# Gathering each chunk of edges once into a ring in three of four graph layers

## The chip, the cores and the metric

The kernel runs on one core of a Trainium2 chip. The metric is the device time of one execution in microseconds, lower is better. The engines named below are PE (matrix products and transposes), PEld (its weight loads), DVE (vector), ACT (scalar functions), POOL (here the issuer of indirect gathers) and SP (the issuer of plain DMAs). Each runs its own program in order, and semaphores order them against each other.

## The reference, cut to what matters

There are 6250 nodes of 128 features and 100000 edges `src -> dst`, sorted by `dst`. Four residual layers follow each other; each one normalizes the rows, and then reads for every edge the row of its source node and reduces it into the destination node:

```
h = max(layernorm(x), 0);  x = x + GAT(h)      # softmax over 8 heads
h = max(layernorm(x), 0);  x = x + GCN(h)      # agg = segment_sum(x[src], dst)
h = max(layernorm(x), 0);  x = x + PNA(h)      # mean, std, min, max of m over the edges of dst
h = max(layernorm(x), 0);  x = x + GATv2(h)    # e = leaky_relu(x_l[src] + x_r[dst]) @ att, softmax
```

## The kernel before, in words

The sorted edges are cut into 782 chunks of 128 edges, and the nodes into 49 tiles of 128. A step is one pair of chunk and node tile; a chunk whose edges end in two tiles makes two steps, so there are 830 real steps, padded to 832. Eight steps are a group, which makes 104 groups. `build_steps` finds the steps, the source indices of each (`src_idx`, one column a step) and the rows of masks that the passes read; at its end it multiplies the two output weights of the PNA layer into one (`WF`).

Then come four passes over the steps, with a stretch between two that normalizes and makes the next table: `gat_pass` (names `e_`), `gat_to_gcn`, `sum_pass` (`s_`, the GCN sum), `gcn_to_pna`, `moments_pass` (`m_`, PNA), `pna_to_gatv2`, `gatv2_pass` (`v_`). Each is a Block: its engines meet at a barrier, and behind each stands a further Block in which SP clears the semaphores of the stage (`Semaphores.clear`, L172 to L176).

In each pass POOL issues 832 indirect gathers (`gather_step`, L843), one a step, each of 128 rows of a table in HBM, straight into the step's buffer `G`. A gather of a group waits until the buffer's old content is used: the sum pass has two groups of buffers and waits for the products of group k-2 (`mm_done`), the others have four (`pair_done` in the moments pass, `rh_done` in GATv2).

- In the sum pass PE multiplies a one-hot matrix `S` (made by DVE) with the step's 131 columns of `G` (L1774): 128 features, a column of ones, and two columns from which the index of each node's last edge is read later. ACT copies the latter two per group (L1730).
- In the moments pass PE transposes `G` (`turn`, L1949), DVE runs two scans over the group for minimum and maximum (L1933), PE turns the results back, ACT copies them, SP stores them to HBM (L1851, four stores of 256 KB a group) and loads a mask per group (L1843); PE also sums rows and squares (L1974, L1975), and DVE adds these up (L1917).
- In GATv2 SP loads a row of node numbers per group (`v_LR`, L1403) and three small masks (L1406). ACT makes `v_ST` from the row (L1426); PE gets the destinations' rows with it (L1595) and adds the transposed sources (`turn`, L1605). A score, softmax weights, weighted rows (`v_RH`, L1446), sums (L1642) and DVE's additions (L1551) follow. The transposes of the group's first half stand in PE's program two groups ahead of its sums.

SP's programs in these passes are loops over four groups.

## Time and profile before

| | us |
|---|---|
| median of 3 runs | 4851.42 (4849.71 to 4853.84) |
| profiled execution | 4856.34 |
| its span in the trace | 4854.5 |
| PE busy | 3344.1 (69%) |
| POOL busy | 3361.6 (69%) |
| DVE busy | 3192.1 (66%) |
| ACT busy | 2438.8 (50%) |

The profile takes one execution. Its page groups instructions by line, engine and operation, with their busy time, the mean of one, and the idle time of the engine ahead of them with what ended it. "issue" there is idle time for which no wait is seen. The granted TensorE clock over the span was 0.728 of full speed. No engine is busy all the time, and since the passes differ in what they wait for, each is read by itself.

### The profile page before, as it was taken

How to read it: one execution, taken by the hardware profiler on the slowest of the kernel's cores; microseconds unless marked ns; L12 is line 12 of the kernel's file. 1: busy time of each engine (PE TensorE's matmuls, PEld its weight loads, DVE VectorE, ACT ScalarE, POOL GpSimd, SP SyncE). 2: the span in 40 equal slices, each digit the busy share in tenths (PEclk: the TensorE clock that was granted, in tenths of full speed). 3: DMA queues.
4: the chain of work that ended last, by engine and by line, in shares of the span. 5: the costliest groups of instructions: out<-in, count | busy, mean ns of one | idle time of the engine just before them, and what ended most of it. 6: DMA issues, size and time to landing. Idle time of an engine off the chain costs nothing. (4 is left out here: it accounts for less than half of the span.)

```text
span 4854.5 us, 93740 instructions
## 1 busy us (share of the span) xinstructions
PE 3344.1 (69%) x21392; PEld 2884.2 (59%) x21393; DVE 3192.1 (66%) x8151; ACT 2438.8 (50%) x5530; POOL 3361.6 (69%) x3552
## 2 busy tenths in 40 slices
PE   4888888887433333333567777777696888888886
PEld 2666666666333333333456667666664777777775
DVE  5888888887533333333577777777665666776767
ACT  4666666664200000000467777777635566666664
POOL 4777777774677777777577777777523777777773
PEclk8555555555755555655789999999898788888887
DMA  5333333331122222212356666666522333333332
GB/s 121 87 86 86 86 85 86 86 85 44 51 52 52 52 52 51 52 52 52 92 170 184 181 185 184 184 182 185 154 72 40 75 79 79 79 80 79 81 77 71
DMA packets 367934, 464.86 MB, mean 96 GB/s; under 512 B 104804, under 2 KB 271191, under 8 KB 367828
## 3 DMA queue, kind: packets, MB, share of 16 engines
q0 software_dynamic: 109184, 229.49, 20.9%
q1 hardware_dynamic: 253364, 232.62, 15.7%
q10 hardware_dynamic: 5280, 1.58, 0.2%
q8 instruction: 36, 0.59, 0.1%
q14 instruction: 70, 0.57, 0.0%
HBM read 330.15 MB, written 134.06 MB: 96 GB/s over the span
## 5 line engine op out<-in xcount | busy, mean ns | idle before, releaser
L843 POOL DMA_INDIRECT e_G<-dr_tab,src_idx x832 | 810.4, 974 | 277.0 <-issue 253.4
L843 POOL DMA_INDIRECT v_G<-dr_tab,src_idx x832 | 793.2, 953 | 265.1 <-issue 247.1
L843 POOL DMA_INDIRECT s_G<-dr_tab,src_idx x832 | 788.3, 947 | 271.1 <-issue 266.0
L843 POOL DMA_INDIRECT m_G<-dr_tab,src_idx x832 | 787.1, 946 | 265.4 <-issue 247.4
L1774 PE MATMUL s_OUT<-s_G,s_S 128*128 128x131 f32 x1664 | 395.1, 430 | 681.5 <-DMA s_G<-dr_tab,src_idx 653.9
L1774 PEld LDWEIGHTS s_OUT<-s_G,s_S 128*128 128x128 f32 x1664 | 366.5, 330 | 709.9 <-DMA s_G<-dr_tab,src_idx 675.6
L1743 DVE TENSOR_TENSOR ACC<-ACC,s_OUT 128x131 f32 x832 | 242.6, 292 | 673.4 <-PE s_OUT L1774 569.6
L1730 ACT COPY s_G<-s_ends 128x16 f32 (+1 forms) x104 | 21.7, 209 | 1026.4 <-PE s_OUT L1774 1006.9
L1246 PE MATMUL e_OUT<-e_RH,e_S 128*128 128x144 f32 x1664 | 512.4, 477 | 1.9 <-DVE e_RH L1132 1.9
L1917 DVE TENSOR_TENSOR ACC<-ACC,m_OUT 128x256 f32 x832 | 347.3, 417 | 224.4 <-PE m_OUT L1975 125.1
L1246 PEld LDWEIGHTS e_OUT<-e_RH,e_S 128*128 128x128 f32 x1664 | 405.5, 327 | 35.1 <-DVE e_RH L1132 18.2
L1974 PE MATMUL m_OUT<-m_G,m_S 128*128 128x128 f32 x1664 | 343.1, 289 | 42.6 <-DVE ACC L1917 42.2
L1551 DVE SCALAR_TENSOR_TENSOR ACC<-ACC,v_R,v_OUT 128x129 f32 x832 | 287.4, 345 | 82.6 <-PE v_OUT L1642 0.7
L1880 ACT COPY m_XB<-m_BK 128x512 f32<-128x512 f32 x416 | 226.8, 588 | 207.4 <-PE m_BK L1958 203.7
L1975 PE MATMUL m_OUT<-m_SQ,m_S 128*128 128x128 f32 x1664 | 330.6, 281 | 0.0
L1949 PE MATMUL m_GT<-eye,m_G 128*128 128x128 f32 x832 | 135.3, 315 | 264.1 <-DMA m_G<-dr_tab,src_idx 217.3
L1642 PE MATMUL v_OUT<-v_RH,v_S 128*128 128x129 f32 x1664 | 308.7, 341 | 0.9 <-DVE ACC L1551 0.8
L1158 DVE TENSOR_TENSOR ACC<-ACC,e_OUT 128x144 f32 x832 | 252.7, 304 | 84.5 <-PE e_OUT L1246 1.4
L1974 PEld LDWEIGHTS m_OUT<-m_G,m_S 128*128 128x128 f32 x1664 | 263.8, 200 | 66.7 <-DVE ACC L1917 59.7
L1431 ACT COPY v_NXS<-v_NX 128x512 f32<-128x512 f32 x208 | 120.2, 578 | 311.6 <-PE v_NX L1595 308.7
L1949 PEld LDWEIGHTS m_GT<-eye,m_G 128*128 128x128 f32 x832 | 106.4, 160 | 283.2 <-DMA m_G<-dr_tab,src_idx 197.6
L1006 ACT ACTIVATE e_APART<-iota_row,e_LOC 128x128 bf16<-128x128 f32 x832 | 264.1, 388 | 19.4 <-ACT e_LOC L1002 18.9
(353 smaller groups left out, 8274.8 us busy)
## 6 DMA issues: line engine op xcount, KB each, us to landing
dr_ends<-m_XB SPq DMA_DIRECT2D x416, 256.0 KB, 3.3
e_LR<-dr_row_loc SPq DMA_DIRECT2D x104, 256.0 KB
m_MS<-dr_row_start SPq DMA_DIRECT2D x104, 256.0 KB
v_LR<-dr_row_loc SPq DMA_DIRECT2D x104, 256.0 KB
e_G<-dr_tab,src_idx POOLq DMA_INDIRECT x832
s_G<-dr_tab,src_idx POOLq DMA_INDIRECT x832
m_G<-dr_tab,src_idx POOLq DMA_INDIRECT x832
v_G<-dr_tab,src_idx POOLq DMA_INDIRECT x832
```

The lines of the kernel that those rows point to most:

```text
L843: pool.indirect_dma_start(out=out, out_offset=None, in_=table, in_offset=bass.IndirectOffsetOnAxis(ap=g["src_idx"][:, step:step + 1], axis ...
L1006: ins = nc.scalar.activation(APART[:, s, :], g["iota_row"][:], ACT.Square, bias=LOC[:, b, s:s + 1], scale=-1.0)
L1158: V.tensor_tensor(dst, dst, OUT[:, s // 3, (s % 3) * AC:(s % 3 + 1) * AC], ALU.add).then_inc(acc_done, 1)
L1246: nc.tensor.matmul(OUT[:, s // 3, (s % 3) * AC:(s % 3 + 1) * AC], S[:, b % 2, s, :], RH[:, b % 2, s, :], start=True, stop=True).then_inc(m ...
L1551: V.scalar_tensor_tensor(dst, dst, R[:, b % 2, s:s + 1], OUT[:, s // 3, (s % 3) * AC:(s % 3 + 1) * AC], ALU.mult, ALU.add).then_inc(acc_do ...
L1642: nc.tensor.matmul(OUT[:, s // 3, (s % 3) * AC:(s % 3 + 1) * AC], S[:, b % 2, s, :], RH[:, s, :], start=True, stop=True).then_inc(mm_done, 1)
L1743: V.tensor_tensor(dst, dst, OUT[:, b, s // PER, (s % PER) * AC:(s % PER + 1) * AC], ALU.add).then_inc(acc_done, 1)
L1774: ins = nc.tensor.matmul(OUT[:, b, s // PER, (s % PER) * AC:(s % PER + 1) * AC], S[:, b, s, :], G[:, b, s, :], start=True, stop=True)
L1917: V.tensor_tensor(dst, dst, OUT[:, q % 3, (s % 2) * 2 * D:(s % 2 + 1) * 2 * D], ALU.add).then_inc(acc_done, 1)
L1949: ins = nc.tensor.transpose(GT[:, s * P:(s + 1) * P], G[:, b, s, :], g["eye"][:])
L1974: nc.tensor.matmul(OUT[:, q % 3, lo:lo + D], S[:, c, s, :], G[:, b, s, :], start=True, stop=True)
L1975: ins = nc.tensor.matmul(OUT[:, q % 3, lo + D:lo + 2 * D], S[:, c, s, :], SQ[:, c, s, :], start=True, stop=True)
```

## The change

Three of the four passes (sum, moments, GATv2; the GAT pass stays) now gather each chunk once. 98 picks of 8 chunks are 784 gathers (`pick_chunks`), with the indices in `chunk_src`.

In the sum pass the picks go into a ring of 16 picks, and PE reads a step's slot in the ring by an address that it loads from a row of numbers (`load_slots`). SP waits for the chunks of a group and tells PE (`arrived`). In the moments pass and GATv2 the ring holds 8 picks, and SP copies each step's slot into the step's buffer `G` by a DMA inside SBUF (128 rows of 512 B, 64 KB), eight a group (`copy_steps`). SP's programs in these passes are written out in full: 5081 rows of program in the whole kernel, 331 before. From the 13th group on (`SETTLED`) SP loads the counts to wait for from a row of numbers (`load_picks`). A pick waits for the pick four before it, and, from the 9th on, for the copies of a group that has used the slot; in the sum pass for products of a group nine earlier. The order on SP in the moments pass is: wait for buffers, wait for chunks, copies(k), mask(k+1), stores(k-2). In GATv2 it is: row of nodes(k+1), wait for buffers, wait for chunks, copies(k), masks(k-1).

Further edits: the Blocks of semaphore clears are gone, and SP clears a stage's semaphores at the start of the next Block (`clear_retired`). The weight products `WF` and nine weight loads move from the end of `build_steps` to the start of the sum pass. The index of each node's last edge is computed at the start of the moments pass (`rows_of_ends`), so that the sum pass has 129 columns instead of 131, no copy L1730 and fewer starting steps. `build_steps` makes the new rows of numbers: more DVE instructions, a fourth transpose for each of 7 columns, and three more loads.

```
+def pick_chunks(g, pool, table, ring, j):
+    r = j % 4
+    wait(pool, g["picked"][r], g["chunks_picked"][r] + 16 * GROUP * (j // 4) if j >= 4 else 0)
+    if j >= CRING:
+        k = j - CRING + 6
+        pool.wait_ge(g["copied"][k % 4], g["rows_copied"][k % 4] + 16 * GROUP * (k // 4 + 1))
+    for c in range(j * GROUP, (j + 1) * GROUP):
+        pool.indirect_dma_start(out=ring[:, c % (CRING * GROUP), :], out_offset=None, in_=table[:, :],
+                                in_offset=bass.IndirectOffsetOnAxis(ap=g["chunk_src"][:, c:c + 1], axis=0)).then_inc(g["picked"][r], 16)
+def wait_for_chunks(nc, g, sp, k, stood):
+    if k < SETTLED:
+        for r in range(min(4, k + 1)):
+            sp.wait_ge(g["picked"][r], g["chunks_picked"][r] + 16 * GROUP * ((k - r) // 4 + 1))
+    else:
+        for r, count in enumerate(load_picks(nc, mybir.EngineType.SP, g, k)):
+            wait_alone(sp, g["picked"][r], count + g["chunks_picked"][r], stood)
+def copy_steps(nc, g, sp, ring, k, out):
+    for s, slot in enumerate(load_copies(nc, g, k)):
+        sp.dma_start(out(s), ring[:, bass.ds(slot, 1), :].rearrange("p o d -> p (o d)")).then_inc(g["copied"][k % 4], 16)
...
 def sum_pass
-                for k in range(GROUPS):
-                    wait(pool, mm_done, k - 1)
-                    for s in range(GROUP):
-                        gather_step(g, pool, table[:, :], G[:, k % 2, s, 0:D], k * GROUP + s, gathered[k % 2])
+                for j in range(PICKS):
+                    wait(pool, picked[j % 4], 16 * GROUP * (j // 4))
+                    wait(pool, mm_done, j - RING + LAG + 1 if j >= RING else 0)
...
+                    slots = load_slots(nc, mybir.EngineType.PE, g, k * GROUP)
-                    pe.wait_ge(ends_in, k + 1)
-                    pe.wait_ge(gathered[b], base[b] + 16 * GROUP * (i + 1))
+                    pe.wait_ge(arrived, k + 1)
...
 def moments_pass
+                for k in range(GROUPS):
+                    wait(sp, pair_done, (k - Q + 1) * PAIRS)
+                    wait_for_chunks(nc, g, sp, k, stood)
+                    copy_steps(nc, g, sp, ring, k, lambda s: G[:, k % Q, s, :])
+                    if 3 <= k + 1 < GROUPS:
+                        masks(k + 1)
+                    if k >= 2:
+                        store(k - 2)
...
-                    pe.wait_ge(gathered[b], base[b] + 16 * GROUP * (i + 1))
+                    pe.wait_ge(copied[b], base[b] + 16 * GROUP * (i + 1))
...
 def gatv2_pass
+                for k in range(GROUPS):
+                    if k + 1 < GROUPS:
+                        nodes(k + 1)
+                    wait(sp, rh_done, GROUP * (k - 3))
+                    wait_for_chunks(nc, g, sp, k, stood)
+                    copy_steps(nc, g, sp, ring, k, lambda s: G[:, k % 4, s, 1:AC + 1])
+                    if k >= 1:
+                        masks(k - 1)
...
-                        pe.wait_ge(gathered[b], base[b] + 16 * GROUP * (i + 1))
+                        pe.wait_ge(copied[b], base[b] + 16 * GROUP * (i + 1))
```

How the order of instructions moves is seen on SP. Before, a turn of its loop in the moments pass is one mask load and four stores (`m_XB` holds the results, `dr_ends` is HBM); this is the first mask of a turn and three of its stores:

```order
L1843 ISA
L1843 DMA m_MS<-dr_row_start 128x1024
L1850 ISA
L1851 ISA
L1851 DMA dr_ends<-m_XB 128x2x256
L1850 REGISTER_ALU
L1851 ISA
L1851 DMA dr_ends<-m_XB 128x2x256
L1850 REGISTER_ALU
L1851 ISA
L1851 DMA dr_ends<-m_XB 128x2x256
```

In the change, SP in the middle of the moments pass (`shared` is the ring; TENSOR_LOAD reads a row of numbers into registers), from the end of one group's copies to the start of the next:

```order
L892 DMA m_G<-shared 128x128
L1976 DMA m_MS<-dr_row_start 128x1024
L1982 DMA dr_ends<-m_XB 128x2x256 x4
L185 TENSOR_LOAD rows
L185 ISA x8
L122 REGISTER_ALU x4
L177 TENSOR_LOAD rows
L892 ISA
L892 DMA m_G<-shared 128x128
L892 ISA
L892 DMA m_G<-shared 128x128
```

The mask and the four stores stay in one row, and behind them stand two register loads, twelve register instructions and eight pairs of an address and a copy.

SP in GATv2 before, one group in the loop:

```order
L1403 ISA
L1403 DMA v_LR<-dr_row_loc 128x1024
L1406 DMA v_MS<-dr_row_start 8x128
L1406 DMA v_ME<-dr_row_end 8x128
L1406 DMA v_MF<-dr_row_first 8x128
```

And in the change, again from the last copy of one group to the first of the next:

```order
L892 DMA v_G<-shared 128x129
L1463 DMA v_MS<-dr_row_start 8x128
L1463 DMA v_ME<-dr_row_end 8x128
L1463 DMA v_MF<-dr_row_first 8x128
L1458 DMA v_LR<-dr_row_loc 128x1024
L185 TENSOR_LOAD rows
L185 ISA x8
L122 REGISTER_ALU x4
L177 TENSOR_LOAD rows
L892 ISA
L892 DMA v_G<-shared 128x129
```

The copies of a group stand behind the load of the node row of the next group and behind both register loads; the masks of a group now stand behind the copies of the next one.

## Rows read from the trace of the kernel before

**Rows 1.** Page, groups: busy us, mean ns of one | idle before, its enders.

```profile
L843 POOL DMA_INDIRECT v_G<-dr_tab,src_idx x832 | 793.2, 953 | 265.1 <-issue 247.1
L843 POOL DMA_INDIRECT s_G<-dr_tab,src_idx x832 | 788.3, 947 | 271.1 <-issue 266.0
L843 POOL DMA_INDIRECT m_G<-dr_tab,src_idx x832 | 787.1, 946 | 265.4 <-issue 247.4
L1774 PE MATMUL s_OUT<-s_G,s_S 128*128 128x131 f32 x1664 | 395.1, 430 | 681.5 <-DMA s_G<-dr_tab,src_idx 653.9
```

**Rows 2.** Busy time by stretch (sum, moments): length, engines (xcount), PEclk, DMA share, GB/s.

```profile
1250.00:2300.00 1050.00, 388.31 (x1663) 359.71 (x1661) 376.95 (x964) 34.15 (x131) 784.21 (x828) 0.59 0.20 52
2430.00:3400.00 970.00, 697.19 (x5325) 656.44 (x5326) 754.11 (x950) 742.21 (x1533) 733.49 (x776) 0.92 0.61 182
```

**Rows 3.** Tile views: durations, first and last start; who waited for v_G (us, times).

```profile
L843 POOL DMA_INDIRECT s_G<-dr_tab,src_idx x832: 941/947/1790, 1276.7 to 2330.9; - x167
...
L843 POOL DMA_INDIRECT m_G<-dr_tab,src_idx x832: 941/947/1071, 2426.8 to 3466.5; - x167
...
L1605 PE MATMUL v_GT<-eye,v_G x832: 272/273/476, 3770.1 to 4807.0; 128*128 128x128 f32 x167
...
  POOL v_G L843: 18.1, 23
```

**Rows 4.** Timeline of DVE, one group of the moments pass: start, us, what, idle before.

```profile
2902.72 2.35 DVE L1933 TENSOR_TENSOR_SCAN m_XT<-m_MN,m_XT,m_GT 128x1024 f32<-128x1024 bf16 x1
2904.98 2.32 DVE L1933 TENSOR_TENSOR_SCAN m_XT<-m_MS,m_XT,m_GT 128x1024 f32<-128x1024 bf16 x1
2907.22 3.21 DVE L1917 TENSOR_TENSOR ACC<-ACC,m_OUT 128x256 f32 x6
2911.85 0.42 DVE L1917 TENSOR_TENSOR ACC<-ACC,m_OUT 128x256 f32 x1 [1.42 <-PE m_OUT L1975]
```

**Rows 5.** Timelines of PE and SP in the same group.

```profile
2908.79 1.06 PE L1949 MATMUL m_GT<-eye,m_G 128*128 128x128 f32 x8 [3.02 <-DMA m_G<-dr_tab,src_idx]
...
2911.33 2.67 SPq L1851 DMA_DIRECT2D dr_ends<-m_XB  x4
```

**Rows 6.** Views by source line: duration of one on SP and PEld, ns min/median/max.

```profile
L1851 SPq DMA_DIRECT2D dr_ends<-m_XB x416: 372/372/1664, 2452.6 to 3486.4; - x139
...
L154 PEldq TENSOR_LOAD <-tile_row x311: 587/592/781, 92.0 to 4803.5; - x156
```

**Rows 7.** DMA view: queue's share of 16 engines; issues, KB each, median us to landing.

```profile
q1 hardware_dynamic: 253364, 232.62, 15.7%
...
dr_ends<-m_XB SPq DMA_DIRECT2D x416, 256.0 KB, 3.3
...
f_OWN<-dr_own SPq DMA_DIRECT2D x16, 192.0 KB, 2.5
```

**Rows 8.** Timelines of ACT, PE and SP in GATv2, and busy time of two groups.

```profile
4237.25 1.15 ACT L1426 ACTIVATE v_ST<-v_SQ,ones 128x1024 bf16<-128x1024 bf16 x1 [0.20 <-ACT v_SQ L1423]
...
4247.07 0.60 PE L1605 MATMUL v_GT<-eye,v_G 128*128 128x128 f32 x4
...
4247.80 0.36 SPq L1403 DMA_DIRECT2D v_LR<-dr_row_loc  x1
...
4257.26 1.15 ACT L1426 ACTIVATE v_ST<-v_SQ,ones 128x1024 bf16<-128x1024 bf16 x1 [0.20 <-ACT v_SQ L1423]
...
4238.40:4258.40 20.00, 17.67 (x140) 15.62 (x140) 13.78 (x39) 12.33 (x32) 15.12 (x17) 0.83 0.34 80
```

**Rows 9.** The semaphore clears, and DVE's first instruction behind one such Block.

```profile
L176 SPq EVENT_SEMAPHORE_RANGE_CLEAR  x265: 25/30/49, 89.0 to 4827.9; - x133
...
4828.27 0.20 DVE L2558 TENSOR_SCALAR rd<-ACC 128x49 f32<-128x49 f32 x1 [3.29 <-PEq L172]
```

**Rows 10.** Timelines of PE and ACT at the end of build_steps.

```profile
79.86 1.09 PE L592 MATMUL ps_t<-eye,WF 128*128 128x128 f32 x8 [0.90 <-DVE src_idx L571]
...
88.23 0.28 ACT L442 COPY WF<-ps_t 128x128 f32<-128x128 f32 x1
```

More of the change, by code:

```diff
@@ L57, in whole_program_tensors @@
     g["rows_gathered"] = [16 * IT, 0, 0, 0]
+    g["copied"] = [ctx.enter_context(nc.semaphore(f"copied{b}")) for b in range(4)]
+    g["rows_copied"] = [0, 0, 0, 0]
+    g["chunks_picked"] = [0, 0, 0, 0]
+    g["picked"] = [ctx.enter_context(nc.semaphore(f"picked{r}")) for r in range(4)]
     sb("eye", [P, P], F32)
@@ L157, in load_tiles, with load_slots, load_copies, load_picks @@
     return vals
+def load_slots(nc, engine, g, lo):
+    _, vals = nc.values_load_multi_w_load_instructions(
+        g["slot_row"][:, bass.ds(lo, GROUP)], engines=[engine], min_val=0, max_val=RING * GROUP - 1,
+        skip_runtime_bounds_check_because="the row holds the low bits of the chunks' numbers")
+    return vals
+def load_copies(nc, g, k):
+    _, vals = nc.values_load_multi_w_load_instructions(
+        g["copy_row"][:, k * GROUP:(k + 1) * GROUP], engines=[mybir.EngineType.SP], min_val=0, max_val=CRING * GROUP - 1,
+        skip_runtime_bounds_check_because="the row holds the low bits of the chunks' numbers")
+    return vals
+def load_picks(nc, engine, g, k):
+    _, vals = nc.values_load_multi_w_load_instructions(
+        g["pick_row"][:, 4 * k:4 * k + 4], engines=[engine], min_val=16 * GROUP, max_val=16 * GROUP * GROUPS)
+    return vals
 class Semaphores:
-    def __init__(self, nc, ctx, prefix):
-        self.nc, self.ctx, self.prefix, self.all = nc, ctx, prefix, []
+    def __init__(self, nc, g, prefix):
+        self.nc, self.g, self.prefix, self.all = nc, g, prefix, []
+        self.held = ExitStack()
     def __call__(self, name):
-        self.all.append(self.ctx.enter_context(self.nc.semaphore(self.prefix + name)))
+        self.all.append(self.held.enter_context(self.nc.semaphore(self.prefix + name)))
         return self.all[-1]
-    def clear(self):
-        with self.nc.Block() as block:
-            @block.sync
-            def _(sp):
-                for s in self.all:
-                    sp.sem_clear(s)
+    def retire(self):
+        if self.g["retired"] is not None:
+            self.g["retired"].held.close()
+        self.g["retired"] = self
+def clear_retired(g, sp):
+    if g["retired"] is not None:
+        for s in g["retired"].all:
+            sp.sem_clear(s)
 def build_steps(nc, g, x, src, dst, w, H0, XPA, lo_f, hi_f):
@@ new lines, in _ @@
+                act.wait_ge(w_done, BATCHES)
+            @block.sync
+            def _(sp):
+                clear_retired(g, sp)
+                for k in range(GROUPS):
+                    if k < SETTLED:
+                        for r in range(min(4, k + 1)):
+                            sp.wait_ge(picked[r], 16 * GROUP * ((k - r) // 4 + 1))
+                    else:
+                        for r, count in enumerate(load_picks(nc, mybir.EngineType.SP, g, k)):
+                            wait_alone(sp, picked[r], count, stood)
+                    sp.sem_inc(arrived, 1)
@@ L1832, in _ @@
             def _(pool):
-                for k in range(GROUPS):
-                    wait(pool, pair_done, (k - Q + 1) * PAIRS)
-                    for s in range(GROUP):
-                        gather_step(g, pool, table[:, :], G[:, k % Q, s, :], k * GROUP + s, gathered[k % Q])
+                for j in range(PICKS):
+                    if j == 1:
+                        pool.iota(tile_base[:], pattern=[[P, TILES]], base=P - 1, channel_multiplier=0).then_inc(based, 1)
+                    pick_chunks(g, pool, table, ring, j)
```

434 lines of the change are left out of this document (258 added, 176 removed).

## The prediction, made before the changed kernel ran

> **What bounds the kernel now.** I read the page's groups first, then the stretches, the tile views and the timelines of single groups. In the groups [rows 1] the three gather rows that the change touches look alike: about 0.95 us of work and, spread over 832 gathers, about 0.32 us of idle time, nearly all "issue", so POOL waits for nothing and still needs some 1.25 us a gather. Eight are 10.0 us a group, and 832 are 1040 us; by first and last start the sum pass's gathers take 1054 us and those of the moments pass 1040 [rows 3]. So each pass has a floor of 104 x 10.0 us. What differs is how far the rest lies below it.
>
> In the sum pass nothing else is near: PE is busy for 388 of 1050 us [rows 2], and its products wait 653.9 us for gathers [rows 1]. In the moments pass the group of [rows 4, 5] shows DVE's two scans, seven additions and a wait, and PE waiting 3.02 us for the gathers ahead of the transposes. Eight additions at the row's mean 0.535 us are 4.3 us, with the scans about 8.9 us of DVE a group: 1.1 us of slack under POOL's 10.0, no more. In GATv2 the transposes run from 3770 to 4807 [rows 3], 10.0 us a group as well, but this is a coincidence of two rates: PE is busy for 17.67 of 20.00 us at a granted clock of 0.83 [rows 8], it never waits for a gather there, and it is POOL that waits 18.1 us for ACT's `v_RH` [rows 3]. There PE's own turn sets the pace, not the gathers.
>
> **Sum pass.** 784 gathers instead of 832 take away 48 x 1.25 = 60 us, and nothing else on the path comes close (388 of 1050 us busy). PE gets one register load per group, 0.59 us by [rows 6], in a group where it is idle for over half of 10 us. The gain could be a little less: SP now stands between the last gather and PE, and a pick waits for the one four before it, 30 us earlier. Bounds -55 and -62, taken -60. The weight products moved to its start lie under the first eight gathers (10 us) on an idle PE; if they took longer than that, the ring of 16 picks lets POOL go on, so this costs nothing.
>
> **Moments pass.** The same 60 us can go only as far as everything else follows. A chunk that serves two steps is gathered once, and the order of picks is that of the chunks: as 48 steps find their chunk already there, groups early in the pass still need a new pick each, and the saving is collected later. By the inputs' steps groups 0 to 39 need pick k, the last need pick k-6. POOL thus still sets 10.0 us for 40 groups; the other 64 groups have 58 picks, 9.06 us each. DVE's 8.9 us would follow; SP is the question. It now issues, per group, two register loads (1.2 us by [rows 6]), some 14 register instructions and semaphore waits (30 ns for a clear on SP in [rows 9], 50 ns allowed: 0.7 us), eight copies, a mask (0.4) and four stores (2.67 us by [rows 5]). For a copy the nearest row is a store's issue of 0.372 us [rows 6]; with the address instruction and the steps between I take 0.50 us, and 0.67 us (a quarter of 2.67) as the upper end, 0.40 as the lower. With 0.50 SP needs 9.0 us a group, with 0.67 10.3. Value taken: a pace of 9.2 us where POOL allows it, 64 x (10.0 - 9.2) = 51 us, less 8 us at the end of the pass, where the last group's copies (1.9 us of loads, 4.0 of issue, 2.2 to landing) now stand behind the last gather, and 3 us for the DMA engines below: -40. Bounds -54 and, at 0.67, 104 x 10.3 + 8 - 1040 = +39.
>
> The DMA engines are the other resource: they are busy for 0.61 of this pass [rows 2]. SP's queue moved 232.62 MB in 15.7% of 16 engines' span [rows 7], 12.2 engine-ms, so 832 copies of 64 KB (54.5 MB) add 2.9 engine-ms, 180 us of all 16 over some 1000: about 0.79 after the change. That is not full, but transfers will queue behind each other.
>
> **GATv2.** Fewer gathers give nothing, since PE sets the pace. What the copies may cost is read from the chain that they join. SP now issues, in order, the node row of group k+1 (which waits for `v_ST` of group k-1), then the waits, loads and copies of group k, for which PE's transposes wait. In [rows 8] `v_ST` ends at 4237.25 + 1.15 = 4238.40 and the transposes that will need those copies start at 4247.07: 8.67 us of room. The row of SP: node row 0.4, two register loads 1.2, register work and waits 0.7, seven copies at 0.50 ahead of the last 3.5, and the last to landing 2.2 (between 2.5 us for 192 KB and less for 64 KB, [rows 7]): 8.0 us. It fits by 0.7 us. If it doesn't, two groups take the excess, because `v_ST` of group k+1 ends 4258.41 - 4247.07 = 11.34 us behind these transposes and opens the next round: 52 us over the pass for each us above 8.67. With some groups above it I take +10; bounds -5 (no group late, and the pass opens a little earlier) and +85 (0.67 a copy and 3.3 us of landing as for the stores: 10.3 us, 1.63 x 52).
>
> The Trainium skill, "DMA: Bandwidth & Descriptors", section on the anatomy of one DMA, gives a fixed 2.0 us and bytes over 436 GB/s for a DMA issued by GpSimd, most of it the receipt of the last write. For 64 KB that would be an estimate of 2.15 us in the place of my 2.2, and 2.45 us for the 192 KB that took 2.5: the trace agrees.
>
> **Blocks of clears.** Eight Blocks with 265 clears [rows 9] stand between the stages. A clear is 30 ns, so 8 us at least; DVE's idle time at the last Block is 3.29 us, and eight times this, 26 us, would be all, but a barrier stays. The clears now run on SP while the others start; where SP's first load is what the stage waits for (GAT's first node row), it gains nothing. Taken -15, bounds -8 and -20.
>
> **build_steps.** From 79.86 to 88.51 us PE and ACT do nothing but the weight products [rows 10]: 8.6 us leave the path. The added DVE copies, the fourth transpose in each of seven rounds and three loads stay on it; DVE's 49 columns take 0.20 us [rows 9], so seven copies of 128 columns at 0.2 to 0.3 us and a few conversions are about 3 us. Taken -6, bounds -9 and 0. Computing the last edges' index at the start of the moments pass lies under its first 10 us of gathers; without that cover it would cost some 15 small DVE instructions, about 5 us.
>
> **Sum.** -60 - 40 + 10 - 15 - 6 = -111 us. On the profiled execution that is 4856.3 - 111 = 4745; that execution stands 4.9 us above the median, so against the median of 4851.4 I forecast **4740**.
>
> **Rivals.**
> *The copies run at SP's limit.* At 0.58 us a copy SP needs 9.6 us a group in the moments pass and 8.5 in GATv2's chain; with the queueing of 0.79 busy DMA engines the moments pass keeps 10.0 us and loses the 8 us at its end, and GATv2 +15: -60 + 8 + 15 - 21 = -58, **4793**. For it: SP's row has little slack in both passes. Against: 0.372 us for the issue itself.
>
> *Slower.* The same place, one step on: from about 0.68 us a copy the whole change loses. SP's row is then 10.4 us in the moments pass (104 x 10.4 + 8 - 1040 = +50) and 9.3 in the chain (+31), against -81 for the rest. At 0.80 us: SP 11.4 us, +154; chain 10.1, +74; total +147, **4998**. What speaks for it: a copy with its address in a register stands in no row, and a store in a loop costs 0.67 with its register work. The Trainium skill, same page, "Rules for kernel authors", says to merge small transfers, and that under 64 KB one pays mostly overhead; these copies lie just at that size. The rows show the overhead as issue time on SP, and the decision falls at 0.68 us.
>
> *GATv2 gains too.* If its pace of 10.0 us were POOL's after all, a pace of 9.5 us would give 50 us more: **4680**. Against it: PE has no wait for gathers in its turn.
>
> *The sum pass's pace is not the gathers' issue* but their 64 KB each or PE's new address loads: no -60, **4800**. Against: DMA share 0.20 there.
>
> **Chances.** Forecast, 4705 to 4778: 0.50. SP's limit, 4778 to 4840: 0.20. Slower: 0.12. GATv2 gains too, 4665 to 4705: 0.12. No gain in the sum pass: 0.06. The range reaches from 4693 to 4845, which leaves out the slower case and part of the fourth. A measurement can tell about 0.2%, some 10 us, from no change. Faster by more than that 0.85, within it 0.03, slower 0.12.
>
> **What would show it.** Right: gathers x784 at about 1.25 us in three passes; the sum pass 980 to 995 us long; the moments pass 1000 us with SP's row between 9 and 9.5 us a group; PE's waits for copies in GATv2 below 20 us; no Blocks of clears. Wrong: an SP copy above 0.6 us from issue to issue; PE waiting for `v_G` copies in most groups; POOL waiting for copies in the ring; a lower or higher granted clock than 0.83 in GATv2, which moves its pace by itself.

## The result, and the profile after

The changed kernel takes **4934.08 us** against 4851.99 us for the kernel before on the same chip: a ratio of 1.0173, 95% interval 1.0162 to 1.0185. It is slower by 82 us where 111 us of gain were forecast, and it lies outside the range. The profiled execution has a span of 4931.0 us against 4854.5, so its 76.5 us can be laid out by stretch. The ends of the stretches are first and last starts in the tile views of `s_G`, `m_XT` and `v_GT`. For the kernel before, `s_G` and `v_GT` stand in [rows 3]; the scan that writes `m_XT` is this one, from the tile view of `m_XT`:

```profile
L1933 DVE TENSOR_TENSOR_SCAN m_XT<-m_MN,m_XT,m_GT x104: 2339/2346/2348, 2440.4 to 3478.2; 128x1024 f32<-128x1024 bf16 x104
```

Of the changed kernel, the views of the tiles `s_G`, `m_XT` and `v_G`:

```profile
L1802 POOL DMA_INDIRECT s_G<-dr_tab,chunk_src x784: 940/944/1062, 1268.0 to 2245.5; - x196
```

```profile
L2100 DVE TENSOR_TENSOR_SCAN m_XT<-m_MN,m_XT,m_GT x104: 2339/2347/2348, 2371.9 to 3529.9; 128x1024 f32<-128x1024 bf16 x104
```

```profile
L1672 PE MATMUL v_GT<-eye,v_G x832: 271/273/476, 3814.5 to 4887.2; 128*128 128x128 f32 x167
...
  PE v_GT L1672: 87.0, 73
  POOL shared L875: 34.2, 22
```

| stretch, us | before | after | difference |
|---|---|---|---|
| start to first gather of the sum pass | 1276.7 | 1268.0 | -8.7 |
| gathers of the sum pass, first to last | 1054.2 | 977.5 | -76.7 |
| to the first scan of the moments pass | 109.5 | 126.4 | +16.9 |
| scans of the moments pass, first to last | 1037.8 | 1158.0 | +120.2 |
| to the first transpose of GATv2 | 291.9 | 284.6 | -7.3 |
| transposes of GATv2, first to last | 1036.9 | 1072.7 | +35.8 |
| to the end of the span | 47.5 | 43.8 | -3.7 |

So the sum pass gained more than the 60 us of its term, the moments pass and GATv2 lost 156 us in their own stretches, and the stretch ahead of the first scan lost 17 more. A group of the moments pass takes 1158.0 / 103 = 11.24 us (10.08 before), one of GATv2 some 10.35 (10.00). The page's groups show the two passes apart:

```profile
L875 POOL DMA_INDIRECT shared<-dr_tab,chunk_src x1568 | 1497.6, 955 | 646.7 <-issue 474.5
L1802 POOL DMA_INDIRECT s_G<-dr_tab,chunk_src x784 | 739.8, 944 | 241.9 <-issue 238.3
L1893 PE MATMUL s_OUT<-s_G,s_S 128*128 x1664 | 378.5, 419 | 584.5 <-SPq L1837 563.9
L2116 PE MATMUL m_GT<-eye,m_G 128*128 128x128 f32 x832 | 153.4, 345 | 332.9 <-DMA m_G<-shared 308.1
```

In the sum pass a gather still takes 944 ns and some 0.31 us of idle time, and PE waits for it as in [rows 1]. The 1568 gathers of the other two passes have 0.41 us of idle time each, and not all of it is "issue": POOL now waits for something else. And PE waits 308.1 us for `m_G`, which is no longer written by a gather, but by SP's copies. Who waits for these, from the view of tile `m_G`:

```profile
L892 SPq DMA_DIRECT2D m_G<-shared x832: 485/509/1483, 2363.4 to 3524.1; - x167
...
  PE m_GT L2116: 308.1, 91
...
  POOL shared L875: 130.2, 81
```

The busy time by stretch (length, then PE, PEld, DVE, ACT, POOL, the granted clock, the DMA share, GB/s), for the sum pass, the moments pass and GATv2:

```profile
1250.00:2240.00 990.00, 386.51 (x1698) 358.69 (x1697) 373.01 (x946) 12.60 (x30) 748.47 (x793) 0.60 0.21 54
2400.00:3500.00 1100.00, 763.65 (x5488) 723.32 (x5488) 764.32 (x981) 762.04 (x1569) 702.84 (x745) 0.88 0.69 208
3850.00:4850.00 1000.00, 879.69 (x6728) 773.70 (x6727) 676.89 (x1853) 599.14 (x1442) 693.42 (x734) 0.81 0.51 126
```

No engine in this view is busy all the time in the moments pass: PE, DVE and ACT are busy for 0.69 of it, POOL for 0.64 (0.76 in [rows 2]), and the DMA engines for 0.69, not the 0.79 of the forecast. The limit is the one engine without a column here. SP's timeline over one group, from the first copy of one to the first copy of the next:

```profile
2900.51 5.01 SPq L892 DMA_DIRECT2D m_G<-shared  x8
2905.56 0.59 SPq L1976 DMA_DIRECT2D m_MS<-dr_row_start  x1
2906.20 2.29 SPq L1982 DMA_DIRECT2D dr_ends<-m_XB  x4
2911.70 0.50 SPq L892 DMA_DIRECT2D m_G<-shared  x1
```

From 2908.5 to 2911.6 SP is not idle; these are registers. The view by source line, for L185 (the counts to wait for) in the same window:

```profile
L185 SPq FUSED_REGOPS  x4: 147/150/155, 2909.5 to 2910.2; - x4
L185 SPq SEQ_ASSERT  x4: 18/18/18, 2909.7 to 2910.4; - x4
L185 SPq TENSOR_LOAD <-rows x1: 907/907/907, 2908.5 to 2908.5; - x1
```

So the 11.2 us of this group are: eight copies 5.05 (2900.51 to 2905.56), the mask 0.64, four stores 2.33, the load of the counts 0.95, four assertions that a loaded count lies in its bounds 1.02 (2909.48 to 2910.50), the waits on them 0.53, the load of the copies' slots 0.56, an address 0.11. There is no gap in which SP waits for another engine. That holds for the whole pass: in the view of SP's waits between 2400 and 3500 us, all of them add up to 18.7 of 1100 us, and the two longest rows are these.

```profile
SPq L1976 <- DVE m_XT L2100: 7.4, 17, 0.6
SPq L883 <- DMA shared<-dr_tab,chunk_src: 7.0, 3, 3.0
```

**SP's row of instructions is the pace.**

GATv2, in the timelines of ACT, SP and PE:

```profile
4302.26 1.15 ACT L1493 ACTIVATE v_ST<-v_SQ,ones 128x1024 bf16<-128x1024 bf16 x1 [0.20 <-issue]
```

```profile
4303.43 0.36 SPq L1458 DMA_DIRECT2D v_LR<-dr_row_loc  x1
4306.59 5.42 SPq L892 DMA_DIRECT2D v_G<-shared  x8
```

```profile
4310.38 0.61 PE L1672 MATMUL v_GT<-eye,v_G 128*128 128x128 f32 x4
4313.66 0.65 PE L1672 MATMUL v_GT<-eye,v_G 128*128 128x128 f32 x4 [1.27 <-DMA v_G<-shared]
```

`v_ST` ends at 4303.41. The transposes at 4313.66 are the first half of a group and wait for all eight of its copies (those at 4310.38 are the second half of the group before); they start 10.25 us behind `v_ST`. The chain of the prediction had 8.0 us for this, and 8.67 us of room.

So PE now waits for copies, but it does not wait longer. PE's waits over the pass, from 3770.1 us in the kernel before and from 3814.5 us in the changed one, each to the last transposes:

```profile
PE v_NX L1631 <- ACT v_fac L1435: 98.6, 98, 2.6
...
PE v_GT L1672 <- DMA v_G<-shared: 87.0, 73, 2.4
PE v_NX L1698 <- ACT v_fac L1502: 19.3, 28, 2.6
```

All of PE's waits add up to 122.7 us before and 126.4 us after: the wait for the copies took the place of one for ACT that stood right behind the same transposes. What grew is PE's busy time, by 34.6 us, and the granted clock is lower (the view by stretch, before and after):

```profile
3770.10:4807.30 1037.20, 909.91 (x7203) 800.41 (x7202) 716.84 (x1963) 635.80 (x1535) 768.21 (x811) 0.83 0.34 78
3814.50:4887.50 1073.00, 944.51 (x7204) 830.91 (x7202) 718.96 (x1963) 639.60 (x1535) 720.09 (x763) 0.80 0.50 123
```

The clock's two levels are 1.2 and 2.4 GHz, so 0.83 is about 0.34 of the pass at the lower one and 0.80 about 0.40. In this trace GATv2's 35.8 us appear as slower work of PE, not as more waiting.

### The profile page after: what moved, and what is told of

It is laid out like the page before. It is cut to its first block and busy times, and to the rows that moved or that the text cites. A ratio compares the mean times of both kernels' runs of the same rounds, so it can differ in the third digit from the quotient of the medians.

```text
span 4931.0 us, 100165 instructions
## 1 busy us (share of the span) xinstructions
PE 3418.6 (69%) x21401; PEld 2958.2 (60%) x21402; DVE 3201.7 (65%) x8186; ACT 2425.0 (49%) x5426; POOL 3237.6 (66%) x3409
## 5 line engine op out<-in xcount | busy, mean ns | idle before, releaser
L875 POOL DMA_INDIRECT shared<-dr_tab,chunk_src x1568 | 1497.6, 955 | 646.7 <-issue 474.5
L1802 POOL DMA_INDIRECT s_G<-dr_tab,chunk_src x784 | 739.8, 944 | 241.9 <-issue 238.3
L1893 PE MATMUL s_OUT<-s_G,s_S 128*128 x1664 | 378.5, 419 | 584.5 <-SPq L1837 563.9
L1893 PEld LDWEIGHTS s_OUT<-s_G,s_S 128*128 128x128 f32 x1664 | 353.3, 323 | 609.4 <-issue 609.4
L1849 DVE TENSOR_TENSOR ACC<-ACC,s_OUT 128x129 f32 x832 | 241.2, 290 | 598.0 <-PE s_OUT L1893 494.4
L2116 PE MATMUL m_GT<-eye,m_G 128*128 128x128 f32 x832 | 153.4, 345 | 332.9 <-DMA m_G<-shared 308.1
L2141 PE MATMUL m_OUT<-m_G,m_S 128*128 128x128 f32 x1664 | 350.0, 294 | 43.8 <-DVE ACC L2059 38.7
L2116 PEld LDWEIGHTS m_GT<-eye,m_G 128*128 128x128 f32 x832 | 121.6, 177 | 351.4 <-DMA m_G<-shared 164.3
L1709 PEld LDWEIGHTS v_OUT<-v_RH,v_S 128*128 128x128 f32 x1664 | 274.3, 249 | 13.6 <-ACT v_RH L1513 6.2
L1662 PE MATMUL v_NX<-v_ST,v_XR 128*128 128x128 bf16 x2496 | 260.2, 272 | 27.2 <-DVE v_others L1548 27.2
```

The source lines that it names most:

```text
L875: pool.indirect_dma_start(out=ring[:, c % (CRING * GROUP), :], out_offset=None, in_=table[:, :], in_offset=bass.IndirectOffsetOnAxis(ap=g[ ...
L1662: ins = nc.tensor.matmul(NX[:, s * P:(s + 1) * P], XR[:, bass.ds(tiles[step], 1), part, :].rearrange("p o d -> p (o d)"), ST[:, b % 2, ste ...
L1709: nc.tensor.matmul(OUT[:, s // 3, (s % 3) * AC:(s % 3 + 1) * AC], S[:, b % 2, s, :], RH[:, s, :], start=True, stop=True).then_inc(mm_done, 1)
L1802: pool.indirect_dma_start(out=G[:, c % (RING * GROUP), 0:D], out_offset=None, in_=table[:, :], in_offset=bass.IndirectOffsetOnAxis(ap=g["c ...
L1893: ins = nc.tensor.matmul(OUT[:, b, s // PER, (s % PER) * AC:(s % PER + 1) * AC], S[:, b, s, :], G[:, bass.ds(slot, 1), :].rearrange("p o c ...
L2116: ins = nc.tensor.transpose(GT[:, s * P:(s + 1) * P], G[:, b, s, :], g["eye"][:])
```

## The experiments

Theory A is what the timeline suggests: the row of instructions on SP. Against it stood B, the bytes of the copies and the DMA engines; and, from the fifth run on, theory C, that time taken from the row is given back by other parts of it. Theory D came out of the runs: a loop through the ring, in which a pick waits for copies and those copies for a pick. In the table, the moments and GATv2 columns are first to last start of the scans and of the transposes. The runs are from several chips; each ratio is to the kernel before on the same chip, and two runs are best compared by it.

| run | edit | median us | ratio to before, 95% | moments | GATv2 |
|---|---|---|---|---|---|
| after | | 4934.08 | 1.0173 [1.0162, 1.0185] | 1158.0 | 1072.7 |
| e1 | no assertions of bounds | 4880.78 | 1.0059 [1.0042, 1.0076] | 1121.9 | 1052.2 |
| e2 | half the bytes | 4931.80 | 1.0159 [1.0142, 1.0176] | 1161.9 | 1069.3 |
| e3 | moments gathered directly | 4806.90 | 0.9905 [0.9889, 0.9922] | 1035.7 | 1070.3 |
| e4 | copies first in GATv2 | 4931.27 | 1.0159 [1.0142, 1.0176] | 1165.4 | 1064.9 |
| e5 | e1, two stores | 4854.25 | 1.0014 [1.0005, 1.0024] | 1107.3 | 1048.0 |
| e6 | e5, e4 | 4858.56 | 1.0026 [1.0016, 1.0037] | 1101.3 | 1055.5 |
| e7 | ring in the sum pass alone | 4768.63 | 0.9836 [0.9820, 0.9853] | 1035.4 | 1035.4 |
| e8 | e3, e1, e4 | 4787.04 | 0.9873 [0.9857, 0.9890] | 1036.6 | 1057.8 |
| e9 | loose ring | 4916.87 | 1.0138 [1.0121, 1.0155] | 1151.3 | 1064.0 |
| e10 | e6, loose ring | 4812.98 | 0.9921 [0.9904, 0.9938] | 1067.9 | 1043.8 |
| e11 | e10, stores on ACT | 4799.87 | 0.9897 [0.9880, 0.9913] | 1055.7 | 1042.1 |
| e12 | e7, clear in pieces | 4752.98 | 0.9811 [0.9797, 0.9824] | 1033.3 | 1035.0 |

**e1, no assertions of bounds** on the loaded counts.

```
-        g["pick_row"][:, 4 * k:4 * k + 4], engines=[engine], min_val=16 * GROUP, max_val=16 * GROUP * GROUPS)
-    return vals
+        g["pick_row"][:, 4 * k:4 * k + 4], engines=[engine], min_val=16 * GROUP, max_val=16 * GROUP * GROUPS,
+        skip_runtime_bounds_check_because="the row holds counts made from the chunks' numbers")
+    return [v & 0x7FFF for v in vals]
```

> From the second group of twelve on, SP no longer asserts the bounds of the four loaded counts but masks them (same waits, same copies, same bytes), which by the trace of the change takes 4 x (0.147 + 0.018 us and their gaps, 0.25 in all) off SP's row per group and adds four register operations at 0.07: -0.75 us. Theory A (SP's row of issues sets the moments pass, 11.24 us a group): the moments pass -70 us (10.5 a group), GATv2 -10 to -25 us, total about 4850 (4835 to 4865). Theory B (the 16 DMA engines or the queue, crowded by the copies, set it): nothing changes, 4925 to 4940.

The time falls by 53 us, which is between the ranges of A and B: the moments pass by 0.35 us a group, where the expectation had 0.75 (1.0 for the assertions, less four register operations), and GATv2 by 20.5 us. What became of the rest shows in the loads, seen by source line between 2500 and 3400 us, first of the changed kernel and then of this run (ns min/median/max):

```profile
L177 SPq TENSOR_LOAD <-rows x80: 520/524/546, 2502.1 to 3395.8; - x80
```

```profile
L177 SPq TENSOR_LOAD <-rows x83: 521/767/1614, 2500.6 to 3394.7; - x83
```

The load of the slots stands closer behind the stores now, and takes up to 1.6 us. The Trainium skill, "DMA: Bandwidth & Descriptors", section "Latency and other measured facts", gives a floor of about 600 ns for such a load. On SP the 524 ns lie under it, and the 302 ns of L185 in e11 (below) far under it; here the measurement decides.

**e2, half the bytes**: in the moments pass a copy moves 64 of a step's 128 columns and leaves out the rest, with the same 128 rows.

```
-                    copy_steps(nc, g, sp, ring, k, lambda s: G[:, k % Q, s, :])
+                    copy_steps(nc, g, sp, ring, k, lambda s: G[:, k % Q, s, 0:D // 2], D // 2)
```

> In the moments pass each copy moves only the first 64 of 128 columns of a step (the other half of the step's buffer is zero, so the outputs of this layer and of the next are not the reference's): 128 rows of 256 B instead of 512 B, with the same number of DMAs and rows. Theory A: the issue of a copy stays at about 0.51 us and the moments pass at 11.2 us a group, 4920 to 4940 in all. Theory B: the copies' load on the DMA engines falls, the issues get shorter and the pass with them: at least 30 us less, below 4905.

Nothing moves: the time, the pace (11.28 us a group) and the issue of a copy are those of the changed kernel, while the DMA share falls from 0.69 to 0.63. The views by source line and by stretch:

```profile
L892 SPq DMA_DIRECT2D m_G<-shared x832: 485/509/951, 2362.3 to 3525.3; - x167
```

```profile
2400.00:3500.00 1100.00, 766.90 (x5485) 726.37 (x5486) 760.88 (x976) 758.63 (x1562) 703.76 (x745) 0.87 0.63 185
```

B falls for the moments pass as far as bytes go; the 128 rows a copy stay, and against the DMA engines as a limit speak SP's waits of 18.7 us above. A copy costs SP its 0.51 us whether it moves 64 KB or 32. That is the side of the rule in the Trainium skill, "DMA: Bandwidth & Descriptors", section "Rules for kernel authors" (merge small transfers, under 64 KB one pays mostly overhead), on which the prediction's slower rival leaned; in this pass the overhead that counts is on the issuing engine.

**e3, the moments pass gathers into its steps again**, from POOL with `src_idx`, and SP copies nothing there.

```
-                for j in range(PICKS):
...
-                    pick_chunks(g, pool, table, ring, j)
+                for k in range(GROUPS):
...
+                    wait(pool, pair_done, (k - Q + 1) * PAIRS)
+                    for s in range(GROUP):
+                        gather_step(g, pool, table[:, :], G[:, k % Q, s, :], k * GROUP + s, copied[k % Q])
...
-                    wait(sp, pair_done, (k - Q + 1) * PAIRS)
-                    wait_for_chunks(nc, g, sp, k, stood)
-                    copy_steps(nc, g, sp, ring, k, lambda s: G[:, k % Q, s, :])
```

> The moments pass gathers each step straight into its buffer as before the change (832 gathers, no copies, no register loads on SP); the sum pass, GATv2 and all the rest are those of the change. Theory A: the moments pass goes back to about 1064 us from 1204, so 4934 - 140 = 4794 (4780 to 4810), about 1.2% faster than before. If the loss came from elsewhere in that pass (SP's program written out, the last edges' index at its start, the order of masks and stores), it stays above 4830.

In theory A's range: the pass goes back to 10.06 us a group, and 127 us leave the time, 122 of them between the scans. All that the moments pass lost between its scans is the way by ring and copies.

**e4, the copies first in GATv2's row on SP**, then the masks of two groups back, then the node row.

```
-                    if k + 1 < GROUPS:
-                        nodes(k + 1)
                     wait(sp, rh_done, GROUP * (k - 3))
                     wait_for_chunks(nc, g, sp, k, stood)
                     copy_steps(nc, g, sp, ring, k, lambda s: G[:, k % 4, s, 1:AC + 1])
-                    if k >= 1:
-                        masks(k - 1)
+                    if k >= 2:
+                        masks(k - 2)
+                    if k + 1 < GROUPS:
+                        nodes(k + 1)
```

> In GATv2 SP issues the copies of group k first, then the masks of group k-2, then the node row of group k+1, so that no copy stands behind the wait for v_ST of group k-1; the same DMAs otherwise. Theory A2 (GATv2's loss is the chain v_ST, node row, copies, transposes, 10.24 us long in the trace of the change against 8.84 of room before): PE no longer waits for v_G, the period goes from 10.35 back to 10.0 us, -36 us: 4898 (4885 to 4910). Theory B2 (SP or the DMA engines have too much to do in GATv2, or the granted clock is lower): no change, 4925 to 4940.

A miss: 3 us instead of some 36, and 8 us in the pass itself. PE no longer waits for `v_G`, but again 79.4 us for ACT's `v_fac`; its waits add up to 125.5 us, and its clock is 0.81. What stands behind the copies is late in their place, and DVE waits for it. From the waits of this run between 3900 and 4830 us:

```profile
DVE v_running L1567 <- DMA v_MF<-dr_row_first: 83.6, 49, 2.4
```

SP waits for others for 0.8 us of a group of 10.3 there, so its own row is some 9.5 us, and an order can do little more than choose who waits.

**e5, two stores of 512 KB instead of four of 256, on top of e1.**

```
-                    for q in range(PAIRS):
-                        sp.wait_ge(xb_done, PAIRS * k + q + 1)
+                    for q in range(0, PAIRS, 2):
+                        sp.wait_ge(xb_done, PAIRS * k + q + 2)
                         lo = k * GROUP + 2 * q + 1
-                        sp.dma_start(rows[:, lo:lo + 2, :], XB[:, k % 2, q]).then_inc(stored[k % 2][q], 16)
+                        sp.dma_start(rows[:, lo:lo + 4, :], XB[:, k % 2, q:q + 2].rearrange("p q s c -> p (q s) c")).then_inc(stored[k % 2][q], 16)
```

> As e1 (bounds masked instead of asserted), and the moments pass stores a group's results with two DMAs of 512 KB instead of four of 256 KB: the same bytes and the same rows of 1 KB, two issues of SP fewer. Against e1's 4881 us and 10.89 us a group. Theory A (what counts is the number of instructions in SP's row): 2 x 0.55 us less a group, 9.8 us, POOL's 10.0 now next: moments pass about -90 us, total 4790 (4775 to 4810). Theory C (SP's row is held by the making and draining of descriptors, which the register load behind the stores pays in e1, 0.53 us become 1.45 and more): the issues just get longer, less than 30 us gained, 4850 to 4885.

Two issues of about 0.5 us are gone, and the pass gains 0.14 us a group; the time lies in theory C's range, at its lower end. What C says of descriptors no run shows. The same loads, by source line between 2500 and 3400 us:

```profile
L177 SPq TENSOR_LOAD <-rows x84: 520/1362/1811, 2498.7 to 3390.5; - x84
```

```profile
L185 SPq TENSOR_LOAD <-rows x84: 304/1132/1494, 2506.9 to 3398.8; - x84
```

They took 0.52 and 0.70 us in the changed kernel. Most of what leaves the row comes back as longer loads behind the stores. A second thing shows in the scans: the first 39 groups take 11.4 us each in the mean, the later ones 10.4 (11.2 and 11.3 in the changed kernel). The first 40 are those that need pick k just in time.

**e6, all three.** The edits are those of e1, e4 and e5.

> e5 with the order of e4 in GATv2 (copies, masks of group k-2, node row). In e4 the waits of PE for copies went away but DVE's scan waited 84 us for the masks that now stand behind the copies, since SP's row of 9.7 us leaves no room in a group of 10.0; here the row is 0.75 us shorter. Theory A2: both waits go, GATv2 at 10.0 to 10.05 us a group, -10 us against e5. If the masks are late all the same, e6 is not below e5.

Nothing is added up: 4859 is not below e5. The start is as slow, 11.2 us a group for the first 39 and 10.4 behind them, and GATv2 takes up to 10.7 us early and 10.0 late; DVE still waits there for masks.

**e7, the ring in the sum pass alone**: e3's edit in GATv2 too.

> Both the moments pass and GATv2 gather straight into their buffers as before the change; only the sum pass has its ring, and the clears, the weight products and the last edges' index are where the change puts them. e3 (moments pass alone undone) took 4807. If GATv2's copies cost 36 us in the change: 4771 (4760 to 4782). If they cost what the trace's chain of copies says only in part and the rest is the granted clock: 4790 or more.

4768.6 us, 77.5 us faster than the kernel before on the same chip, and in the range of the first answer. Both passes are back at their old pace (1035.4 us each), the sum pass keeps its gain, and in GATv2 PE is busy for 910.8 us at a clock of 0.82. From this span to the changed kernel's there are 166 us: 123 between the scans, 37 between the transposes, 6 elsewhere.

**e8, direct moments, the ring in GATv2 without assertions and with its copies ahead**: e3, e1 and e4 together.

> e3 (moments pass gathers straight) with GATv2 of e6: bounds masked and the order copies, masks, node row. Theory A2: GATv2's loss of 36 us comes back, 4807 - 36 = 4771, the same as e7 within 8 us, since GATv2's pace is PE's own and fewer gathers give nothing there. If GATv2 were paced by the gathers after all, e8 would be up to 50 us below e7.

A miss: 18 us above e7, where 8 were allowed. GATv2 gains nothing by its ring even so: 1057.8 us against 1035.4 in e7. Its early groups take up to 10.6 us, its late ones 9.9 to 10.1; e10 shows what held the early ones.

**e9, the ring's wait made exact.** A pick that reuses its place waits for the copies of a group that it names by a fixed distance (six on); here it names the last group that reads the place, by constants that hold for these edges alone.

```
-        k = j - CRING + 6
+        k = j - CRING + sum(j - CRING >= first for first in (14, 42, 57, 70, 80, 89))
```

> The changed kernel, in which a pick of eight chunks waits, before it reuses its place in the ring, for the copies of exactly the last group that still reads that place, instead of for those of the group six after it, which it names now (the loosened wait is right for these edges alone). Theory A, SyncE's row of instructions sets the moments pass (11.2 us a group, with no idle time): the moments pass stays at 11.0 to 11.3 us a group, and GATv2, whose row on SyncE is 9.7 us of 10.3, keeps 10.2 to 10.4; time 4925 to 4940. Theory D, the loop of a pick that waits for copies which wait for a pick sets it: moments 10.2 to 10.6 us a group, GATv2 10.0; time 4820 to 4860.

Theory A's answer, 8 us under its range: the row stays, 11.18 us a group, and GATv2 gains 9 us.

**e10, the same wait in e6.**

> The kernel of all three edits (no asserts, two stores of 512 KB, copies ahead in GATv2), with the loosened wait of the ring as well. Theory A with the row of SyncE alone: as without the loosened wait, moments 10.6 to 10.8 us a group, 4850 to 4870. Theory D, in which the slow early groups of that kernel (11.2 to 11.6 us in the moments pass, 10.2 to 10.7 in GATv2) are the ring's loop: they fall to the 10.0 to 10.3 of its later groups, the time to 4795 to 4825.

4813.0, in theory D's range: 46 us less than e6 (51 by the two ratios), from the same edit that gave 17 us where the row was the limit. The first 39 groups take 10.4 us instead of 11.2, and GATv2's 9.9 to 10.2. POOL's waits between 2350 and 2800 us, first in e6:

```profile
POOL shared L876 <- issue: 100.7, 306, 1.9
POOL shared L876 <- DMA m_G<-shared: 42.5, 18, 3.6
```

and in e10, where the second row is gone:

```profile
POOL shared L876 <- issue: 109.6, 360, 0.3
```

SP waits for 15.9 us in all between 2400 and 3400 us of this run, so its row is the limit again, at 10.4 us. So there are two limits behind each other. In the fixed form, pick j waits for copies of group j - 2 while group j needs pick j. That loop hid under SP's row as long as this was 11.2 us.

**e11, the moments pass's stores issued by ACT** behind its own copies, in e10.

```
+                        if q % 2:
+                            wait_alone(act, xb_done, PAIRS * k + q + 1, stood)
+                            act.dma_start(rows[:, bass.ds(k * GROUP + 2 * q - 1, 4), :],
+                                          XB[:, b % 2, q - 1:q + 1].rearrange("p q s c -> p (q s) c")).then_inc(stored[b % 2][q - 1], 16)
```

> The kernel of all three edits with the loosened wait of the ring, and with the two stores of each group of the moments pass issued by ScalarE behind its own copies, so that SyncE has the copies, the mask loads and the registers alone there. Theory A: SyncE's row of a group falls from about 10.7 us by the stores (1.0 to 1.4) and by the register loads that stand behind them (1.0 to 1.3 us less), to some 8 us, under the 9.4 us that POOL took a group in the sum pass with the same gathers; the moments pass takes 9.4 to 10.0 us a group and the time is 4740 to 4790. Theory D or any limit outside SyncE: moments 10.3 to 10.7, time within 0.3% of the same kernel with SyncE's stores.

The loads are short again, by source line in the same window:

```profile
L177 SPq TENSOR_LOAD <-rows x89: 520/525/1720, 2503.8 to 3397.1; - x89
```

```profile
L185 SPq TENSOR_LOAD <-rows x89: 296/302/440, 2500.1 to 3395.9; - x89
```

SP is idle for some 1.5 us of a group now, and yet the pass takes 10.25 us, not 9.4 to 10.0, and the time is 0.27% below e10's, as a limit outside SP wanted it. By the waits between 2500 and 3400 us the next limit is ACT, which took the stores; no run tests it:

```profile
PE m_BK L2123 <- ACT m_XB L2015: 248.5, 89, 3.6
```

**e12, the clear of `ACC` in pieces, in e7.** Looking for the 16.9 us ahead of the first scan, I found the first gather of the pass.

```
-                V.memset(ACC[:], 0.0).then_inc(acc_done, 1)
-                dve.wait_ge(start, 3)
+                for t in range(TILES - 1):
+                    V.memset(ACC[:, t, :], 0.0).then_inc(start, 1)
+                V.memset(ACC[:, TILES - 1, :], 0.0).then_inc(acc_done, 1)
+                dve.wait_ge(start, 3 + TILES - 1)
```

> The kernel with the ring in the sum pass alone, in which DVE clears ACC ahead of the moments pass in 49 pieces of 256 columns instead of one of 12,544 (10.51 us). In every run with a part of the change so far, the first gather of the moments pass lasts 11.6 to 13.9 us and ends 1.0 us behind this clear; in the kernel before it lasts 1.07 us and the gathers behind it go on beside the same clear. Theory P, the long clear itself keeps POOL out: the first gather ends within 2 to 4 us, the first group's scan starts some 10 us earlier, and the time falls by 8 to 12 us, from 4769 to about 4759. Theory Q, the gather is held by something else that happens to end there: it still lasts 11 to 14 us and the time stays at 4766 to 4771. The clears themselves take longer in pieces (49 at about 0.27 us, the time of the 256 columns of the zero rows, are 13 us against 10.5), so that the first scan could lose 3 us under Q.

The timelines of POOL and DVE at this place, of the changed kernel:

```profile
2338.45 13.83 POOL L875 DMA_INDIRECT shared<-dr_tab,chunk_src  x1 [9.20 <-POOLq L2309]
```

```profile
2340.76 10.51 DVE L2064 MEMSET ACC<- 128x12544 f32 x1 [2.56 <-issue]
```

of e12:

```profile
2337.44 1.06 POOL L864 DMA_INDIRECT m_G<-dr_tab,src_idx  x1 [9.05 <-POOLq L2306]
```

```profile
2337.25 13.15 DVE L2061 MEMSET ACC<- 128x256 f32 x48
```

and of the kernel before:

```profile
2426.82 1.07 POOL L843 DMA_INDIRECT m_G<-dr_tab,src_idx  x1 [11.97 <-POOLq L172]
```

```profile
2429.19 10.51 DVE L1922 MEMSET ACC<- 128x12544 f32 x1 [2.56 <-issue]
```

As theory P wanted it, the gather takes 1.06 us, the first scan starts at 2354.7 instead of e7's 2365.4, and the span is 10.6 us shorter. The two intervals of the ratio just overlap (0.9820 to 0.9853 and 0.9797 to 0.9824), so the trace carries this, not the times alone. (DVE's idle 2.56 us and the 10.51 us of the clear are 13.07 together, about the 13.15 of 48 pieces: by this estimate the clear begins with that idle time, just ahead of the gather.)

But the long clear alone is not the cause, since in the kernel before it held nothing. What differs is what DVE does behind it. In the kernel before that is the scan. In the changed kernel it is a row of casts and scalar operations, and the held gather ends, at 2352.28, with the sixth of them:

```profile
2351.87 0.39 DVE L2075 TENSOR_SCALAR m_digits_i<-m_whole 128x49 int32<-128x49 int32 x1
```

In e3 and e7, too, the two ends lie within 0.02 us. In e12 the same row stands behind a short piece, and no gather is held. So neither the clear nor the row holds it by itself; how the two together do stays open. e12 has the lowest time of all the kernels.

## Why the prediction was wrong

**Right.** The sum pass: 784 gathers at 1.25 us are the pace; its stretch is 978 us long, some 77 less than before. The term was -60; the pass before also had some 15 us of its own pauses between gathers, since 831 steps of 1.25 us are 1039 of its 1054 us, and the pass after has none (783 steps are 979). `build_steps` and the Blocks of clears: -8.7, -7.3, -3.7 and 2.9 us ahead of the moments pass (95.9 us from the last gather of one pass to the first of the next before, 93.0 after) are -23 against -21; no run separates them. That GATv2 is not paced by its gathers: in e10, with fewer of them and SP waiting 1.4 us a group, it still takes 1043.8 us against 1035.4 with all of them (e7). That the DMA engines do not set the moments pass: e2.

By term, -60 became -77, -40 became +140, +10 became +36 and -21 became -23, together the 76.5 us of the span.

**Wrong: the moments pass's row on SP, the step "With 0.50 SP needs 9.0 us a group".** It measured 11.2. The copies were put at 4.0 us (0.50 each) and take 5.05, 0.645 from one to the next with the address; register loads and register work at 1.9 us, and take 3.2, since each of four counts is asserted (1.02 us) and the load behind the stores takes 0.9 us, not 0.6; the mask takes 0.64, not 0.4; only the stores are less, 2.33 for 2.67. That is +1.05 +1.3 +0.24 -0.34 = +2.2 us, and it accounts for the pass. Of the two large errors the one in the register work was the worse sized: the prediction gave a range to the copy alone (0.40 to 0.67, and 0.645 lies in it) and a single value to everything else in the row.

**Wrong: GATv2's chain of 8.0 us, and its price.** The chain measured 10.25: 2.8 us instead of 1.9 between the node row and the first copy, and 5.42 us for eight copies with 1.65 us behind their end, where 3.5 and 2.2 were put. By the prediction's own 52 us for each us above 8.67 that would have been +82; it was +36, and not on that way. The price left out that PE waited about 1 us behind these transposes anyway, for `v_fac` (98.6 us in the pass before), so late copies first took the place of that wait. What lengthened the pass is PE's work at a clock of 0.80 instead of 0.83, which the prediction had only among its signs. That the copies bring it is shown (1070.3 us with them in e3, 1035.4 without in e7); how they do is open. PE's own wait for them is not all of it, as in e4 it is gone and the clock is 0.81.

**Wrong: -51 us for the groups with fewer picks.** No run collected it. With SP's row relieved, first the ring's loop (e6), then SP again (e10) and, by its waits, ACT (e11) held the pass above 10.2 us, against 10.05 without any ring. Whether DVE and PE would follow below 10 was not reached, and stays open.

**Wrong: the 8 us at the end of the pass.** The last gather starts 84 us ahead of the last scan now, since SP is far behind. The loss stands at the start and is 20 us: from the first gather to the first scan it is 33.5 us (2338.45 to 2371.93) instead of 13.6 (2426.82 to 2440.4). Without copies (e7) it is 26.3, and with the clear in pieces as well (e12) 17.3. So 7.2 us are the copies' own way, 9.0 the gather that is held, and 3.7 the rest of what DVE does there now. The prediction had put the last edges' index at this place at nothing, under the first gathers.

**The rivals.** "Slower" had the mechanism of the moments pass, SP's limit, and the wrong point: it wanted 0.68 us a copy, and 0.645 was enough, because its row too had 1.9 us of register work. At its own 0.80 us it would have overshot (4998). "SP's limit" (4793) had the moments pass stay at 10.0 us. The ring's loop was named only among the things that would prove the forecast wrong (POOL waiting for copies), with no price; e6 and e10 give it one, 46 us, once the row is out of its way. Of the signs named in the prediction, all four against it came: 0.645 us from copy to copy, PE waiting 87.0 us for `v_G` in 73 of 104 groups, POOL waiting 130.2 and 34.2 us for copies, and a clock of 0.80 in GATv2.

## What to carry to other kernels

Removing work from the engine that sets a pace is worth what the next engine in line leaves, and an engine that only issues DMAs has a row of its own that no busy column shows: add up its issues, register loads, assertions and waits from one group's timeline before putting anything into it, and give each of them a range. A copy that saves a seventeenth of the gathers but costs an issue for every step must be weighed by its issues, not by its bytes. And a buffer's reuse wait that names a later user than it must closes a loop that shows only when everything else gets faster.

## What the runs showed of the hardware

- A copy of 128 rows inside SBUF costs SP 0.509 us of issue in the median, with 512 B rows and with 256 B rows alike (e2), where a store to DRAM in the kernel before took 0.372 us [rows 6]; the stores behind these copies take 0.48 us in the median, and 0.57 in the group shown. Where ACT issues the stores, single copies on SP take up to 1.33 us (e11), against 0.53 at most in e10.
- A register load on SP is no constant: 0.30 us where SP issues no stores (L185 in e11), 0.52 in the median behind register work (L177 in the changed kernel), 1.1 to 1.4 in the median behind two stores of 512 KB (L185 and L177 in e5). Time taken out of such a row is partly given back there.
- A gather issued by POOL was held for 13.83 us beside a long clear on DVE with casts and scalar operations behind it, and took 1.06 us with the clear in pieces. By the Trainium skill, "SBUF — State Buffer", section "Who interferes with whom", a DVE instruction with at most one SBUF input outside the two-port modes does not contend with GpSimd. A clear has no input, so by that rule it should not hold a gather by itself, and in the kernel before it did not (1.07 us).
- In GATv2 the granted clock fell from 0.83 to 0.80 while PE's waits added up to the same, 122.7 and 126.4 us; the waits only stood in another place.
